# Attention of a batch's last head moved into the next batch's first hops: a loop body of 32 hops in place of 36

## The chip, the cores and the metric

One core of one Trainium2 chip runs the program. The metric is the device time of one execution in microseconds; the time before is 14306.55 us, the median of three runs (14304.7 to 14318.11).

## What is computed

An eight-layer network on x of shape (64, 128, 128): 64 batches of 128 nodes with 128 features. Every layer is added to x after a layer norm. For this change the last layer matters, a product-key memory with eight heads and causal attention:

```python
q = (x @ Wq).reshape(b, n, HEADS, DIM) * DIM ** (-0.5)
kv_scores, indices = _pk(x, Wq_pk, pk_keys)          # top 16 of 16384 keys per row and head, with weights
k = jnp.einsum('bnhk,bnhkd->bnhd', kv_scores, keys_table[ind])
v = jnp.einsum('bnhk,bnhkd->bnhd', kv_scores, values_table[ind])
sim = jnp.where(causal, jnp.einsum('bihd,bjhd->bhij', q, k), neg)
out = jnp.einsum('bhij,bjhd->bhid', softmax(sim), v)
return out.transpose(0, 2, 1, 3).reshape(b, n, HEADS * DIM) @ Wo
```

The layers ahead of it are a graph layer and a four-expert layer gated by a graph attention over 524288 edges (its edge pass takes the first 3.5 ms and is not touched), multi-head attention, a routed feed-forward layer, a graph convolution, an eight-expert layer, and a last graph layer.

## The kernel before, in words

All that the change touches lies in `later_layers` (L1189), which starts at about 3568 us of the span. Five engines run their own streams, written out by hand and joined by semaphores (`wait`). Each stream is a loop over bodies b = 0 to 65 (`run`, L1268; bodies 0 to 2 are written out, 3 to 63 are a hardware loop, 64 and 65 are written out). A body works on three batches at once:

- **front(b)**: the layers of batch b up to the similarities with the product keys, cut into 36 pieces. Pieces 0 to 6 are the four-expert layer, 7 to 13 the attention, 14 to 18 the routed layer, 19 and 20 the convolution, 21 to 30 the eight-expert layer (23 to 30 add one expert each on VectorE), 31 to 33 the last graph layer (its product with the adjacency, its first and its second weight), 34 and 35 the transpose and the four similarity matmuls of 128x512.
- **choice(b - 1)**: the top 16 of the keys and their weights (`choose`, L2026), on VectorE but for one exponential, in hops 1 to 20.
- **back(b - 2)** (PE L1512, ScalarE L1698, VectorE L2100): for head h in hops 4h to 4h + 3, the gathered rows are weighed into keys and values by matmuls with diagonal matrices (`gathered_products`, four of sixteen rows a hop, into kT_ps and v_ps), and at the same time head h - 1 attends: similarity and mask (q = 0), exponential and its transpose (q = 1), product with the values (q = 2), product with Wo and addition to x_cur (q = 3). So hops 0 to 3 only weigh head 0, and hops 32 to 35 (h = 8) only attend for head 7; there the sum goes to xo, which SP stores.

`hop_by_hop` (L1291) sets the order on each engine: in every hop first one piece of the front, then the back's quarter, then a part of the choice. In body 0 VectorE and ScalarE also work off a second pass of the gates (`gate_columns(1)`, 21 pieces), from hop `GATE_HOP` = 15 on; its first piece waits for POOL's last state gathers.

```python
for hop in range(HOPS):
    if front:
        assert next(front, "end") != "end"
    if back:
        back(hop // 4, hop % 4)
    if choice and 1 <= hop <= 20:
        choice((hop - 1) // 5, (hop - 1) % 5)
```

The diagonals of a head's first eight rows are made by VectorE at q = 2 of the head before (L2086), the other eight by ScalarE at q = 0, after the attention's exponential (L1709). POOL (L1330) gathers 128 row sets per batch into a ring of two heads; a slot of head n comes free when the products of head n - 2 are done (`diag_used`), and the index of each half batch must have been copied (L2024). SP loads the routed weights and the adjacency of batch b, and at the end of the body stores the output of batch b - 2. At the end of a body VectorE copies the second half of the index and the next batch's input into x_cur (L2140).

Of the kernel before, what the change touches and what calls it, by code (L numbers as in the profile page):

```python
# [10 lines left out]
B, N, D = 64, 128, 128  # L11
# [26 lines left out]
HOPS = 4 * (HEADS + 1)  # L38
# [1150 lines left out]
def later_layers(nc, io, m):  # L1189
# [21 lines left out]
    with ExitStack() as c:  # L1211
# [55 lines left out]

        def run(eng, body, own=None, links=0):  # L1268


            turns(eng, B, lambda b: body(b, True, not isinstance(b, int) or b > 0, not isinstance(b, int) or b > 1),
                  own, links, peeled=3)
            body(B, False, True, True)
            body(B + 1, False, False, True)
# [14 lines left out]
        GATE_HOP, GATE_MARKS = 15, (5, 11, 17)  # L1289

        def hop_by_hop(front, choice, back, extra=None):  # L1291

            for hop in range(HOPS):
                if front:
                    assert next(front, "end") != "end"
                if back:
                    back(hop // 4, hop % 4)
                if choice and 1 <= hop <= 20:
                    choice((hop - 1) // 5, (hop - 1) % 5)
                if extra and hop >= GATE_HOP:  # L1300
                    extra(hop - GATE_HOP)
            assert not front or next(front, "end") == "end"

        @block.sync
        def _(sp):
# [5 lines left out]
            def body(b, front, choice, back):  # L1311
                if front:
                    wait(sp, S["routed_used"], b)
                    e = sp.value_load(routed_expert[0:1, bass.ds(b, 1)], min_val=0, max_val=16)
                    for l in range(2):
                        sp.dma_start(routed[:, 2 * l:2 * l + 2, :],
                                     experts[bass.ds(e, 1), :, l, :, :].rearrange("o p k c -> (o p) k c"))\
                            .then_inc(S["routed_in"], 16)
                    wait(sp, S["conv_made"], 2 * b)
                    sp.dma_start(adjT[:, :], io["adjT"][bass.ds(b, 1), :, :].rearrange("o n d -> (o n) d"))\  # L1320
                        .then_inc(S["adj_in"], 16)
                if back:
                    wait(sp, S["out_tile"], b - 1)
                    sp.dma_start(io["out"][bass.ds(b - 2, 1), :, :].rearrange("o n d -> (o n) d"), xo[:, :])\
                        .then_inc(S["stored"], 16)
            run(sp, body)
            sp.wait_ge(S["stored"], 16 * B)
# [28 lines left out]
        def _(pe):  # L1356
# [155 lines left out]
            def back(batch, h, q):  # L1512

                n = HEADS * batch + h
                attend, weigh = h >= 1, h < HEADS
# [12 lines left out]
                if attend and q == 3:  # L1528
                    wait(pe, S["out_ready"], n)
                    pe.matmul(att_ps[:, D:2 * D], oT_mem[:, :], mem_wo[:, h - 1, :], start=True, stop=True)\  # L1530
                        .then_inc(S["out_y"], 1)
                if weigh and q == 3:
                    wait(pe, S["zH_ready"], batch + 1)

                    wait(pe, S["acc_made"], n if h == 0 else n - 1)
# [14 lines left out]
            run(pe, body)  # L1550


        @block.scalar
        def _(act):
# [143 lines left out]
            def back(batch, h, q):  # L1698
                n = HEADS * batch + h
                attend, weigh = h >= 1, h < HEADS  # L1700
# [38 lines left out]
            run(act, body)  # L1739


        @block.vector
        def _(dve):
# [356 lines left out]
            def back(batch, h, q, has_choice):  # L2100
                n = HEADS * batch + h
                attend, weigh = h >= 1, h < HEADS
# [7 lines left out]
                if h + 1 < HEADS and q == 2:  # L2110
# [3 lines left out]
                if attend and q == 3:  # L2114
                    wait(dve, S["out_y"], n)
                    if h == HEADS:
                        wait(dve, S["stored"], 16 * batch)
                    else:
                        wait(dve, S["q_made"], n + 1)
                    out = xo if h == HEADS else x_cur  # L2120
# [3 lines left out]
                    if h == HEADS:  # L2124
                        dve.sem_inc(S["out_tile"], 1)

            def body(b, has_front, has_choice, has_back):
# [7 lines left out]
                if has_choice:  # L2135
# [3 lines left out]
                    plain()  # L2139
                    link(dve.tensor_copy(x_cur[:, :], x_all[:, bass.ds(b - 1, 1), :].rearrange("p o d -> p (o d)")))  # L2140
            run(dve, body, own, VECTOR_LINKS)


# [62 lines left out]
```

## Time and profile before

| | before |
|---|---|
| median of 3 runs | 14306.55 us (14304.7 to 14318.11) |
| the profiled execution's own time | 14303.78 us |
| its span, first to last instruction | 14302.0 us |
| mean granted TensorE clock | 0.819 |
| busy: PE, VectorE, ScalarE, POOL | 9259.7 (65%), 9118.2 (64%), 5633.5 (39%), 10191.9 us (71%) |

Times are microseconds from the start of the span, durations of single instructions nanoseconds where the view says so. PE is TensorE's matmuls, DVE VectorE, ACT ScalarE, POOL GpSimd, SP SyncE. L1348 is line 1348 of the kernel. A number in square brackets is the idle time of the engine ahead of an instruction, with what ended it; "issue" is idle time for which the profile shows no cause. A float32 matmul shows as two or four records that overlap, and their ends are modelled.

### The profile page before, as it was taken

To read this page: it belongs to the slowest core of one execution; us is meant where nothing else is said; L and a number is where in the kernel's file an instruction comes from. 1 tells how busy PE (TensorE), PEld (TensorE's weight loads), DVE (VectorE), ACT (ScalarE), POOL (GpSimd) and SP (SyncE) were. 2 spreads that over 40 slices of the span, in tenths; PEclk is the share of its full clock that TensorE was granted. 3 is DMA by queue.
4 is the path that set the end of the run, shared out by engine and by line. 5 is a ranking of instruction groups with operands and counts; after the bars stand their busy time and mean duration, and the time that the engine had idled before them with its cause. 6 is when DMAs were issued, how large, how long until landed. Compare 5 with 4: busy or idle time off the path is not lost.

```text
span 14302.0 us, 237581 instructions
## 1 busy us (share of the span) xinstructions
PE 9259.7 (65%) x66479; PEld 8096.4 (57%) x66479; DVE 9118.2 (64%) x34430; ACT 5633.5 (39%) x15166; POOL 10191.9 (71%) x10520
## 2 busy tenths in 40 slices
PE   0466650000677777777777877777777777777775
PEld 0355540000566666666666766666666666666665
DVE  9877763333666666666666666666666666666663
ACT  0133320000344444444444444445444444444442
POOL 0377777777477777777777777777777777777777
PEclk9876665555698888888888888888888888888887
DMA  5000012222133333333333333333333333333333
GB/s 208 7 6 6 7 30 20 22 23 24 47 108 109 108 108 107 108 107 108 107 108 107 108 109 107 107 107 108 108 108 107 107 107 107 109 108 108 107 107 100
DMA packets 584717, 1256.44 MB, mean 88 GB/s; under 512 B 207145, under 2 KB 309050, under 8 KB 574652
## 3 DMA queue, kind: packets, MB, share of 16 engines
q0 software_dynamic: 466976, 1089.02, 28.3%
q1 hardware_dynamic: 107132, 140.66, 2.9%
q8 instruction: 577, 9.45, 0.3%
q10 hardware_dynamic: 9504, 12.98, 0.3%
q14 instruction: 528, 4.33, 0.1%
HBM read 1153.16 MB, written 88.80 MB: 87 GB/s over the span
## 4 chain that ended last, share of the span: by engine, by line
DVE 34%; PE 18%; issue 13%; POOL 6%; ACT 4%; DVEq 1%; DMA 0%; POOLq 0%; ACTq 0%; PEldq 0%
POOL ring L1348 6%; PE kT_ps L1507 4%; PE v_ps L1508 4%; DVE diag L2086 4%; DVE pair_sum L2057 2%; DVE pair_sum L2061 2%; DVE found L2063 2%; DVE vals_i L2014 2%; DVE rest L2013 2%; DVE vals_i L2016 2%; PE wide L1372 1%; DVE best_i L2014 1%; PE wide L1488 1%; DVE vals L2012 1%; PE wide L1381 1%
## 5 line engine op out<-in xcount | busy, mean ns | idle before, releaser
L1348 POOL DMA_INDIRECT ring<-in_memory,index x8192 | 7892.8, 963 | 2766.5 <-issue 2390.6
L1507 PE MATMUL kT_ps<-diag,ring 128*128 128x128 f32 x16384 | 3518.9, 300 | 127.8 <-DMA ring<-in_memory,index 127.6
L1508 PE MATMUL v_ps<-ring,diag 128*128 128x128 f32 x16384 | 3500.1, 298 | 33.4 <-issue 33.0
L1507 PEld LDWEIGHTS kT_ps<-diag,ring 128*128 128x128 f32 x16384 | 2852.9, 218 | 189.5 <-DMA ring<-in_memory,index 122.2
L1508 PEld LDWEIGHTS v_ps<-ring,diag 128*128 128x128 f32 x16384 | 2815.0, 215 | 0.0
L834 POOL DMA_INDIRECT sorted_src<-moved,place x1120 | 1165.3, 1040 | 908.8 <-DVE place L746 580.9
L1709 ACT ACTIVATE diag<-ident,mem_w 128x128 f32<-128x128 f32 x4096 | 1244.7, 386 | 0.2 <-issue 0.2
L923 POOL DMA_INDIRECT rows<-node_table,index x1056 | 998.8, 946 | 342.7 <-issue 332.4
L2086 DVE TENSOR_SCALAR diag<-ident,mem_w 128x128 f32<-128x128 f32 x4096 | 881.9, 304 | 221.7 <-PE v_ps L1508 185.6
L1003 PE MATMUL ends_ps<-ident,ends 128*32 128x128 f32 x3 | 0.8, 412 | 1403.2 <-DVEq L1159 1403.2
L1772 DVE SCALAR_TENSOR_TENSOR x<-wide,w_exp,x 128x128 f32<-128x128 f32 x512 | 178.6, 349 | 1114.0 <-PE wide L1364 1113.6
L1003 PEld LDWEIGHTS ends_ps<-ident,ends 128*32 128x32 f32 x3 | 0.3, 121 | 1403.6 <-DVEq L1159 1403.5
L1721 ACT ACTIVATE qT_mem<-att_ps 128x128 f32<-128x128 f32 x512 | 141.9, 277 | 1610.3 <-DVE x_cur L2121 1551.9
L1381 PE MATMUL wide<-moe_w,hT 128*128 128x128 f32 x3072 | 518.6, 294 | 190.5 <-ACT hT L1569 187.0
L1359 PE MATMUL small<-ident,z 128*128 128x128 f32 x256 | 111.3, 435 | 787.7 <-DVE z L1760 787.7
L1569 ACT ACTIVATE hT<-wide,moe_b 128x128 f32<-128x128 f32 x1536 | 479.5, 364 | 343.6 <-PE wide L1372 339.6
L1557 ACT ACTIVATE std<-mv,eps_ln 128x1 f32<-128x1 f32 x512 | 150.7, 294 | 1055.6 <-DVE mv L1757 1054.8
L1381 PEld LDWEIGHTS wide<-moe_w,hT 128*128 128x128 f32 x3072 | 425.1, 200 | 228.9 <-ACT hT L1569 224.3
L1372 PE MATMUL wide<-zT,moe_w 128*128 128x128 f32 x3072 | 533.3, 300 | 28.6 <-ACT zT L1561 0.7
L1569 ACT ACT_TABLE_LOAD x380 | 487.5, 1283 | 163.1 <-PE wide L1372 157.4
L1703 ACT ACTIVATE e_mem<-masked,m_mem 128x128 f32<-128x128 f32 x512 | 205.5, 401 | 837.4 <-DVE m_mem L2106 829.2
L1359 PEld LDWEIGHTS small<-ident,z 128*128 128x128 f32 x256 | 45.8, 179 | 832.0 <-DVE z L1760 824.2
(469 smaller groups left out, 21709.0 us busy)
## 6 DMA issues: line engine op xcount, KB each, us to landing
ring<-in_memory,index POOLq DMA_INDIRECT x8192
running<-zero_row SPq DMA_DIRECT2D x48, 1024.0 KB, 26.3
routed<-in_route_wr SPq DMA_DIRECT2D x128, 257.0 KB
sorted_src<-moved,place POOLq DMA_INDIRECT x1120, 2.2
rows<-node_table,index POOLq DMA_INDIRECT x1056, 2.9
segment_first<-zero_row SPq DMA_DIRECT2D x16, 1024.0 KB, 18.0
running<-state ACTq DMA_DIRECT2D x66, 192.0 KB, 2.4
adjT<-in_adjT SPq DMA_DIRECT2D x128, 64.0 KB
```

Source lines behind the costliest of these rows:

```text
L834: pool.indirect_dma_start(out=m["sorted_src"], out_offset=bass.IndirectOffsetOnAxis(ap=place[:, q, l:l + 1], axis=0), in_=moved[:, q, l:l ...
L923: pool.indirect_dma_start(out=rows[:, q, t, :], out_offset=None, in_=m["node_table"], in_offset=bass.IndirectOffsetOnAxis(ap=index[:, q, t ...
L1348: pool.indirect_dma_start(out=ring[:, (h % 2) * TOP + k, :], out_offset=None, in_=io["memory"], in_offset=bass.IndirectOffsetOnAxis(ap=ind ...
L1372: last = pe.matmul(wide[e % 2][:, half * D:(half + 1) * D], w1[:, e, half * D:(half + 1) * D], zT[:, :], start=True, stop=True)
L1381: pe.matmul(y, hT[:, p % 2, half * D:(half + 1) * D], w2[:, p, half, :], start=(half == 0), stop=False)
L1507: pe.matmul(kT_ps[:, 0:D], row[:, 0:D], d, start=(k == 0), stop=(k == TOP - 1))
L1508: last = pe.matmul(v_ps[:, 0:D], d, row[:, D:2 * D], start=(k == 0), stop=(k == TOP - 1))
L1569: last = act.activation(hT[:, e % 2, half * D:(half + 1) * D], wide[e % 2][:, half * D:(half + 1) * D], ACT.Gelu, bias=b1[:, 2 * e + half: ...
L1709: last = act.activation(diag[:, 1, (k - HALF) * P:(k - HALF + 1) * P], ident[:, :], ACT.Copy, scale=mem_w[:, h * TOP + k:h * TOP + k + 1])
L2013: step(lambda v, r, o, i: dve.match_replace(r, o[:, 0:8], v, -3.0e38), lambda v, r, o, i: dve.max_index(i[:, 0:8], o[:, 0:8], v))
L2014: lambda v, r, o, i: dve.max_index(i[:, 0:8], o[:, 0:8], v))
L2086: last = dve.tensor_scalar(diag[:, 0, k * P:(k + 1) * P], ident[:, :], mem_w[:, h * TOP + k:h * TOP + k + 1], None, ALU.mult)
```

## The change

The body has 32 hops. Head 7 of batch b - 3 attends in hops 0 to 3 of body b, beside the weighing of head 0 of batch b - 2; after the last body each engine does the four quarters of the last batch's head 7 by themselves. The front keeps its 36 pieces: hops 25, 27, 29 and 31 take two, one right after the other, ahead of the back's quarter. So pieces 25 and 26 share hop 25, 28 and 29 hop 27, 31 and 32 hop 29, 34 and 35 hop 31. On VectorE the copy of the next input into x_cur moves from the end of the body into hop 3, behind the addition into xo. On SP the store moves behind the adjacency's load, and stores batch b - 3. The second gate pass of body 0 starts at hop 11.

```diff
--- before.py
+++ after.py
@@ -35,7 +35,7 @@
 
 HEADS, TOP, KEYS, RING, HALF = 8, 16, 128, 32, 8
 MHA_HEADS, HID, EXP0, EXP2 = 8, 2 * D, 4, 8
-HOPS = 4 * (HEADS + 1)
+HOPS, DOUBLE_HOPS = 4 * HEADS, (25, 27, 29, 31)
 GATED_FIRST, EARLY_STATES = 1, 20
 
 WEIGHTS = {
@@ -1265,6 +1265,12 @@
         rows_in = [sem(f"rows_in{j}", c) for j in range(4)]
         block = c.enter_context(nc.Block())
 
+        def attends(batch, h):
+            return h >= 1 or not isinstance(batch, int) or batch > 0
+
+        def weighs(batch):
+            return not isinstance(batch, int) or batch < B
+
         def run(eng, body, own=None, links=0):
 
 
@@ -1286,12 +1292,12 @@
         assert used_words <= RING * 2 * D
         gate_carried = diag[:, :, :].rearrange("p a c -> p (a c)")[:, 0:HI * NCH].rearrange("p (n c) -> p n c", c=NCH)
         gate_passes = (slice(0, GATED_FIRST), slice(GATED_FIRST, HI))
-        GATE_HOP, GATE_MARKS = 15, (5, 11, 17)
+        GATE_HOP, GATE_MARKS = 11, (5, 11, 17)
 
         def hop_by_hop(front, choice, back, extra=None):
 
             for hop in range(HOPS):
-                if front:
+                for _ in range(1 + (hop in DOUBLE_HOPS) if front else 0):
                     assert next(front, "end") != "end"
                 if back:
                     back(hop // 4, hop % 4)
@@ -1319,11 +1325,15 @@
                     wait(sp, S["conv_made"], 2 * b)
                     sp.dma_start(adjT[:, :], io["adjT"][bass.ds(b, 1), :, :].rearrange("o n d -> (o n) d"))\
                         .then_inc(S["adj_in"], 16)
-                if back:
-                    wait(sp, S["out_tile"], b - 1)
-                    sp.dma_start(io["out"][bass.ds(b - 2, 1), :, :].rearrange("o n d -> (o n) d"), xo[:, :])\
-                        .then_inc(S["stored"], 16)
+                if back and attends(b - 2, 0):
+                    store(b - 3)
+
+            def store(batch):
+                wait(sp, S["out_tile"], batch + 1)
+                sp.dma_start(io["out"][bass.ds(batch, 1), :, :].rearrange("o n d -> (o n) d"), xo[:, :])\
+                    .then_inc(S["stored"], 16)
             run(sp, body)
+            store(B - 1)
             sp.wait_ge(S["stored"], 16 * B)
 
         @block.gpsimd
@@ -1512,7 +1522,7 @@
             def back(batch, h, q):
 
                 n = HEADS * batch + h
-                attend, weigh = h >= 1, h < HEADS
+                attend, weigh = attends(batch, h), weighs(batch)
                 if attend and q == 0:
                     wait(pe, S["kv_ready"], n)
                     wait(pe, S["q_ready"], n)
@@ -1527,12 +1537,12 @@
                         .then_inc(S["out_made"], 1)
                 if attend and q == 3:
                     wait(pe, S["out_ready"], n)
-                    pe.matmul(att_ps[:, D:2 * D], oT_mem[:, :], mem_wo[:, h - 1, :], start=True, stop=True)\
+                    pe.matmul(att_ps[:, D:2 * D], oT_mem[:, :], mem_wo[:, (h - 1) % HEADS, :], start=True, stop=True)\
                         .then_inc(S["out_y"], 1)
                 if weigh and q == 3:
                     wait(pe, S["zH_ready"], batch + 1)
 
-                    wait(pe, S["acc_made"], n if h == 0 else n - 1)
+                    wait(pe, S["acc_made"], n - 1)
                     pe.matmul(att_ps[:, 0:D], mem_wq[:, h * D:(h + 1) * D], zH[:, :], start=True, stop=True)\
                         .then_inc(S["q_made"], 1)
                 if weigh:
@@ -1548,6 +1558,8 @@
             def body(b, has_front, has_choice, has_back):
                 hop_by_hop(has_front and front(b), None, has_back and (lambda h, q: back(b - 2, h, q)))
             run(pe, body)
+            for q in range(4):
+                back(B, 0, q)
 
 
         @block.scalar
@@ -1697,7 +1709,7 @@
 
             def back(batch, h, q):
                 n = HEADS * batch + h
-                attend, weigh = h >= 1, h < HEADS
+                attend, weigh = attends(batch, h), weighs(batch)
                 if attend and q == 0:
                     wait(act, S["sim_max"], n)
                     act.activation(e_mem[:, :], masked[:, :], ACT.Exp, bias=m_mem[:, :], accum_out=sum_mem[:, :])\
@@ -1737,6 +1749,8 @@
                     wait(act, S["zT"], 5 * b + 5)
                     act.activation(zH_next[:, :], zT[:, :], ACT.Copy).then_inc(S["zH_kept"], 1)
             run(act, body)
+            for q in range(4):
+                back(B, 0, q)
 
 
         @block.vector
@@ -2099,7 +2113,7 @@
 
             def back(batch, h, q, has_choice):
                 n = HEADS * batch + h
-                attend, weigh = h >= 1, h < HEADS
+                attend, weigh = attends(batch, h), weighs(batch)
                 if attend and q == 0:
                     wait(dve, S["sim_made"], n)
                     link(dve.tensor_tensor(masked[:, :], att_ps[:, D:2 * D], causal[:, :], ALU.add))
@@ -2107,22 +2121,26 @@
                 if attend and q == 1:
                     wait(dve, S["exp_mem"], n)
                     link(dve.reciprocal(inv_mem[:, :], sum_mem[:, :]))
-                if h + 1 < HEADS and q == 2:
+                if weigh and h + 1 < HEADS and q == 2:
                     weights_on_diagonals(n + 1, h + 1)
                 if h + 1 == HEADS and q == 2 and has_choice:
                     take_weights(batch + 1, True)
                 if attend and q == 3:
                     wait(dve, S["out_y"], n)
-                    if h == HEADS:
-                        wait(dve, S["stored"], 16 * batch)
-                    else:
+                    if weigh:
                         wait(dve, S["q_made"], n + 1)
-                    out = xo if h == HEADS else x_cur
+                    if h == 0:
+                        wait(dve, S["stored"], 16 * (batch - 1))
+                    out = xo if h == 0 else x_cur
                     dve.scalar_tensor_tensor(out[:, :], att_ps[:, D:2 * D], inv_mem[:, :], x_cur[:, :],
                                              ALU.mult, ALU.add).then_inc(S["acc_made"], 1)
                     wait(dve, S["acc_made"], n)
-                    if h == HEADS:
+                    if h == 0:
                         dve.sem_inc(S["out_tile"], 1)
+                if weigh and h == 0 and q == 3:
+                    plain()
+                    link(dve.tensor_copy(x_cur[:, :],
+                                         x_all[:, bass.ds(batch, 1), :].rearrange("p o d -> p (o d)")))
 
             def body(b, has_front, has_choice, has_back):
                 others = gate_columns(1) if isinstance(b, int) and b == 0 else None
@@ -2136,9 +2154,9 @@
                     copy_index(b - 1, 1)
                     if not has_back:
                         take_weights(b - 1, False)
-                    plain()
-                    link(dve.tensor_copy(x_cur[:, :], x_all[:, bass.ds(b - 1, 1), :].rearrange("p o d -> p (o d)")))
             run(dve, body, own, VECTOR_LINKS)
+            for q in range(4):
+                back(B, 0, q, False)
 
 
 # ---- launch: one core; the inputs laid out as the program reads them ----
```

## Rows read from the trace of the kernel before

**Rows 1.** The page, costliest groups: count | busy us, mean ns | idle us

```profile
L1348 POOL DMA_INDIRECT ring<-in_memory,index x8192 | 7892.8, 963 | 2766.5 <-issue 2390.6
```

**Rows 2.** Line 1348: POOL idle before it, who waited for it (us, times)

```profile
  issue: 2390.6, 7776
  PE v_ps L1508: 212.7, 415
...
  PE kT_ps L1507: 127.6, 22
```

**Rows 3.** Line 2121: durations min/median/max ns, first and last start in us

```profile
L2121 DVE SCALAR_TENSOR_TENSOR xo<-att_ps,inv_mem,x_cur x64: 349/350/352, 3979.1 to 14299.6; 128x128 f32<-128x128 f32 x64
```

**Rows 4.** Windows, busy PE PEld DVE ACT POOL, clock, DMA: seam, hops 1-20, 25-31

```profile
8074.92:8083.44 8.52, 2.17 (x19) 1.89 (x17) 1.99 (x9) 2.05 (x7) 6.62 (x7) 0.84 0.64 186
8083.44:8188.00 104.56, 80.61 (x526) 72.69 (x526) 90.54 (x366) 47.47 (x141) 79.08 (x81) 0.88 0.36 102
...
8201.20:8226.00 24.80, 24.11 (x189) 21.91 (x187) 8.10 (x33) 15.21 (x41) 18.77 (x20) 1.00 0.38 107
```

**Rows 5.** Windows: end of hop 31, old tail (two), start of hop 1

```profile
8059.82:8062.10 2.28, 2.28 (x23) 2.28 (x21) 1.70 (x9) 0.55 (x2) 1.85 (x2) 1.00 0.39 111
8062.10:8068.70 6.60, 3.48 (x18) 2.40 (x17) 2.37 (x9) 4.87 (x11) 4.77 (x7) 0.87 0.36 101
8068.70:8074.92 6.22, 6.22 (x11) 2.73 (x11) 0.00 (x0) 2.07 (x4) 4.72 (x5) 0.59 0.41 110
8083.44:8087.20 3.76, 3.71 (x18) 3.71 (x19) 2.58 (x16) 1.84 (x7) 2.84 (x3) 0.50 0.41 114
```

**Rows 6.** Timeline over the seam between two bodies, VectorE, ScalarE and TensorE

```profile
8075.34 0.35 DVE L2121 SCALAR_TENSOR_TENSOR xo<-att_ps,inv_mem,x_cur 128x128 f32<-128x128 f32 x1 [6.91 <-PE att_ps L1530]
...
8076.24 0.23 DVE L2140 COPY x_cur<-x_all 128x128 f32 x1
...
8079.77 0.23 DVE L1884 COPY x<-x_all 128x128 f32 x1 [3.30 <-issue]
...
8082.28 0.18 DVE L1757 BATCH_NORM_AGGREGATE mv<-stats 128x2 f32<-128x6 f32 x1 [1.88 <-issue]
8082.49 0.29 ACT L1557 ACTIVATE std<-mv,eps_ln 128x1 f32<-128x1 f32 x1 [6.40 <-DVE mv L1757]
...
8083.28 0.48 DVE L2012 MAX8 vals<-sims 128x8 f32<-128x128 f32 x2
8083.49 0.48 PE L1359 MATMUL small<-ident,z 128*128 128x128 f32 x1 [6.02 <-DVE z L1760]
...
8087.42 1.82 DVE L2086 TENSOR_SCALAR diag<-ident,mem_w 128x128 f32<-128x128 f32 x8 [1.09 <-PE v_ps L1508]
```

**Rows 7.** Timeline at the start of head 2: mask, exponential, its first reader

```profile
8098.62 0.29 DVE L2105 TENSOR_TENSOR masked<-att_ps,causal 128x128 f32<-128x128 f32 x1
...
8099.27 0.40 ACT L1703 ACTIVATE e_mem<-masked,m_mem 128x128 f32<-128x128 f32 x1 [3.14 <-DVE m_mem L2106]
...
8099.81 0.33 PE L1523 MATMUL att_ps<-ident,e_mem 128*128 128x128 f32 x1 [1.28 <-ACT e_mem L1703]
```

**Rows 8.** Timeline of hop 32: a small matmul of the last head

```profile
8062.99 0.45 PE L1519 MATMUL att_ps<-kT,qT_mem 128*128 128x128 f32 x2
```

**Rows 9.** Timeline of hops 24 and 25: diagonals, expert 3 on PE, its gelu

```profile
8037.05 2.43 ACT L1709 ACTIVATE diag<-ident,mem_w 128x128 f32<-128x128 f32 x8
...
8037.52 0.61 PE L1372 MATMUL wide<-zT,moe_w 128*128 128x128 f32 x4
...
8038.91 0.33 PE L1523 MATMUL att_ps<-ident,e_mem 128*128 128x128 f32 x1
...
8040.79 0.62 ACT L1569 ACTIVATE hT<-wide,moe_b 128x128 f32<-128x128 f32 x2
```

**Rows 10.** Timeline of body 0 on VectorE: hop 11, and the gate pass

```profile
3616.41 0.29 DVE L1918 TENSOR_TENSOR o_mha<-small,inv 128x128 f32<-128x128 f32 x1 [3.71 <-PE small L1413]
...
3624.97 0.42 DVE L1790 TENSOR_TENSOR ring<-ring,has_edges 128x252 f32<-128x252 f32 x1 [4.60 <-issue]
```

## The prediction

> **What bounds the kernel now.** I first asked the page for the most loaded engine. POOL leads with 71% of the span, and nearly all of it in the attention phase is one line, the gather of rows into the ring [rows 1]. The view of that line splits its idle time: 2390.6 us in front of 7776 gathers is issue, 0.307 each, and 212.7 in front of 415 waits for PE's products to free a ring slot [rows 2]. Those 415 would pay 0.307 anyway (127 us), so POOL really stands still for 85 us, 1.3 per batch. PE in its turn waited for a gather 22 times [rows 2]. So POOL is nearly full but does not set the pace: (14299.6 - 3979.1)/63 = 163.8 us from one batch's last addition to the next [rows 3], against POOL's own (7892.8 + 8192 x 0.307)/64 = 162.6. This is the lid on any gain: 1.3 us per batch, some 85 us in all.
>
> Next the windows over one batch, cut at changes of the limit [rows 4]. Across the loop's seam nothing is full. In hops 1 to 20 VectorE is busy 90.54 of 104.56 us, the rest short gaps between linked operations: VectorE sets that stage, because the choice (top 16) runs there. In hops 25 to 31 PE is busy 24.11 of 24.80: PE sets that stage. In hops 32 to 35 PE still works 3.48 of 6.60 and then 6.22 of 6.22 us, at granted clocks of 0.87 and 0.59 [rows 5]. So the four hops that go are not empty; most of their time is the layers' own matmuls, which stay.
>
> **The change, part by part.** Instructions per batch stay the same; what moves is who waits.
>
> *Head 7's attention beside hops 0 to 3.* Its VectorE work stood in hops 32 to 35, where VectorE idled 6.91 us for PE [rows 6]. Now it stands before and inside the stage that VectorE sets. In hop 0, after the norm, come the mask and the maximum; in hop 1 VectorE waits for ScalarE's exponential, and behind this wait stands the whole choice, which today starts as the norm ends (8083.28) [rows 6]. From the mask's start to PE's use of the exponential takes 8099.81 - 8098.62 = 1.19 us [rows 7]; with the reciprocal and a table load that may end late I take 1.6. Of that VectorE gets back part of the 1.09 it now idles for hop 1's products [rows 6], which themselves come later, since PE's transpose of the exponentials now stands before them: I take 0.4, between 0 and 1.1. In hop 3 come the addition into xo and the copy of the input: 8075.34 to 8076.47 today with the index copy between [rows 6], 0.9 without it. Sum +2.1 us, bounds +1.4 and +2.7. As VectorE is full to hop 20, nothing there takes it back. PE and ScalarE have room beside it.
>
> *The seam.* The copy of the input leaves it (0.23 and its link), and the last addition now waits for one more matmul, the next query (about 0.4): I take 0; bounds -0.3 and +0.4. The refill after the loop's branch, 3.30 us of "issue" before the first VectorE operation and 1.88 before the third, stays [rows 6].
>
> *Four doubled hops.* Today's tail from the last product to the last similarity matmul is 6.60 + 6.22 = 12.8 us [rows 5]. Of its 3.48 busy PE microseconds before the similarities, three small matmuls of the old head take about 0.45 each [rows 8], so the layers' part is 2.1 + 6.2 = 8.3, and it stays. Hop 31's own last matmuls, 2.28 us [rows 5], now come behind the similarities and fill the seam, where PE idles 6.02 us today [rows 6]: -2.3. But a doubled hop has no products between its two pieces to cover the answer of ScalarE. Hop 25: the second expert piece needs the first one's gelu, which stands behind eight diagonal copies and a table load, 8037.05 to 8041.41, while PE began at 8037.52, needs 1.39 us for a whole piece (to 8038.91) and some 0.45 for the next one's first half: idle 2.1 [rows 9]. Hop 27: the gelu comes in time, 0. Hop 29: the second matmul of the last graph layer needs ScalarE's copy of the first, queued behind hop 28's exponential and again 2.43 us of diagonals [rows 9]; counted from the norm's end, 0.6 for mask and maximum, 0.6 for the exponential, 2.4 and 0.3, against 0.8 of matmuls: idle 3.1. Hop 31: transpose, copy, similarities: 0.5. Idle 5.7, less 0.4 of an old wait for a gelu that goes. So 8.3 + 5.3 - 2.3 = 11.3 for 12.8: -1.5 if the similarities run as today. They run at a granted clock of 0.59 [rows 5], after a tail in which PE stood idle nearly half the time; with full clock they take 3.7, and the sum is -4.0. Against that, hop 29's idle can drop the clock a little earlier, under products that PE's own speed sets: a fall costs 1.9 (3.76 us at 0.50) to 2.6 (what the similarities lose) [rows 5]. I take one fall, 2.4, because hop 29's 3.1 us of idle are nearest to today's tail, which has 6.60 - 3.48 = 3.1 and shows one: -1.6, bounds -4.0 (none) and +1.0 (two).
>
> *Queues.* SP's store moves from the body's end to behind the adjacency load; it waits there for hop 3, and the next transfer behind it waits for hop 18 anyway. POOL's program is unchanged. Its second batch head may start once hop 29 has used the slot, which stays ahead of need, and its ring wait at hop 1 stays the same: 0.
>
> *Start.* The second gate pass in body 0 moves from hop 15 to hop 11. VectorE reached that wait 4.60 us early and went on at 3624.97; at hop 11 (3616.41) it stops before the work it did until 3620.37 (3624.97 less 4.60) [rows 10]: +4 us once. The last four hops after the last body repeat the old ones: 0.
>
> **Sum.** +2.1 + 0 - 1.6 = +0.5 us in each of 62 bodies, 31 us, and 4: the profiled execution took 14303.78 (span 14302.0; the median of the runs shown is 14306.55), so 14338. A measurement of this kernel can tell 0.2%, 28.6 us, from no change; the forecast lies on that border.
>
> **Rivals.** (1) Faster: the clock holds through hops 25 to 31. For it: PE is fuller there than in today's tail. Against: an idle stretch of 3.1 us in hop 29. Then -4.0 + 2.1 = -1.9, of which POOL lets 1.3 to 1.35 through: 14303.8 - 84 + 4 = 14224. It decides from a tail gain over 2.1.
> (2) Slower, the clock falls twice: hop 25's 2.1 us idle lets it fall too, at 1.9 more: +2.4 per body, 149 us: 14457. For it: two of three stages show a clock under 0.9 [rows 4]. Against: PE is full on both sides of that gap.
> (3) ScalarE late at the seam. Today it has 6.40 us idle there [rows 6]; with hop 31's key and value copies behind the similarities it has about 3.6. Should its stream need VectorE's 3.30 + 1.88 = 5.2 after the branch, the first norm comes 1.6 later: +2.1 per body, 14438. The Trainium skill, page Runtime: NRT & Kernel Launch, section Instruction fetch mechanics, says that a taken branch out of the fetched pages makes an engine wait for the target page; VectorE's two gaps agree, no row shows ScalarE's.
>
> **Chances.** Forecast 0.40 (its own range 14285 to 14385: 0.02 faster, 0.20 same, 0.18 slower); rival 1 0.35; rival 2 0.15; rival 3 0.10 (0.02 of it same). Together faster 0.37, same 0.22, slower 0.41. The low end takes in rival 1 and a little less gather time, 14205; the high end rival 3 and half of rival 2, 14450.
>
> **What would show it.** Right: the choice's first maximum starts 1 to 2 us later after the norm; PE idles about 2 us for the gelu of the fourth expert and 3 us for the graph layer's copy; the similarities run nearer 3.7 us; hops 1 to 20 last 2 us longer. Rival 1 shows as a granted clock of 1.00 from hop 25 on and POOL's ring waits near their 0.307; rival 2 as a low clock in hops 25 to 28; rival 3 as "issue" before ScalarE's first standard deviation. The prediction is wrong if VectorE does not carry the 2.1 us through hop 20, or if hop 29's order costs PE nothing.

## The result, and the profile after

The changed kernel takes 14290.19 us in the median of 20 runs (14274.3 to 14310.49), the kernel before 14316.25 beside it (20 runs, 14299.93 to 14335.01): ratio 0.9982, interval 0.9976 to 0.9989. It is faster by 0.18%, where 14338 was forecast. The profiled execution took 14286.96 us, with a span of 14285.2 and a mean granted clock of 0.82.

The first view is that of the gather into the ring, the line that nearly fills POOL: durations in ns, then the start of its first and its last gather, then its idle time by what ended it and who waited for it (us, times).

```profile
L1358 POOL DMA_INDIRECT ring<-in_memory,index x8192: 940/946/1470, 3806.3 to 14264.7; - x200
...
  issue: 2440.7, 7897
  PE v_ps L1518: 117.1, 294
...
  PE kT_ps L1517: 115.1, 16
```

Read it as an account. From the first gather to the last, POOL's time is the gathers' busy time, an issue of 0.305 us ahead of each of 8191 (2498 us; e3 below shows 2400.3 in 7874), and whatever else it stood still. That last part is 2440.7 + 117.1 - 2498 = 60 us, 0.93 per batch; before it was 2390.6 + 212.7 - 2498 = 105 us, 1.65 per batch [rows 2]. So 45.5 us of stall go, the gathers take 8.8 more (7901.6 by the page for 7892.8 [rows 1]), and the first one starts 19.7 later, by the same line of the kernel before:

```profile
L1348 POOL DMA_INDIRECT ring<-in_memory,index x8192: 940/946/1469, 3786.6 to 14281.8; - x200
```

Together -17.0 us, as the two profiled executions differ (14286.96 against 14303.78). Every run of this study is read by these terms: when POOL starts, and how long it stands.

Where the 45.5 us come from is to be seen at the seam between two bodies. Timeline of VectorE, ScalarE and TensorE; columns are start, duration, and in brackets the idle time ahead with what ended it.

```profile
7924.77 0.27 ACT L1737 ACTIVATE v_mem<-v_ps 128x128 f32<-128x128 f32 x1
...
7926.59 0.23 DVE L1898 COPY x<-x_all 128x128 f32 x1 [3.00 <-issue]
...
7927.32 0.18 DVE L1771 BATCH_NORM_AGGREGATE mv<-stats 128x2 f32<-128x6 f32 x1
7927.53 0.29 ACT L1569 ACTIVATE std<-mv,eps_ln 128x1 f32<-128x1 f32 x1 [1.95 <-DVE mv L1771]
...
7928.47 0.77 PE L1529 MATMUL att_ps<-kT,qT_mem 128*128 128x128 f32 x2 [4.00 <-issue]
...
7928.94 0.35 DVE L1774 TENSOR_SCALAR z<-x,mv,rstd 128x128 f32<-128x128 f32 x1 [0.91 <-DVE rstd L1773]
...
7930.80 0.49 DVE L2026 MAX8 vals<-sims 128x8 f32<-128x128 f32 x2 [0.20 <-DVE inv_mem L2123]
...
7935.69 1.07 DVE L2100 TENSOR_SCALAR diag<-ident,mem_w 128x128 f32<-128x128 f32 x5 [1.83 <-PE v_ps L1518]
```

Three things differ from [rows 6]. VectorE's second idle stretch, ahead of the aggregation, is gone, and only 0.91 us ahead of z is left. The similarities take 3.70 us, not 6.22 [rows 5]. And TensorE, which waited there for z before, now idles 4.00 us with "issue", although the keys and values that its first matmul needs were copied by 7925.04 (7924.77 + 0.27). Such idle time, for which the view names no cause, is called a stand from here on. The windows from that matmul on and at the similarities show the granted clock, the number ahead of the last two: 0.50, which is the 1.2 GHz level, after the stand, and 1.00, the 2.4 GHz level, at the similarities. Over bodies 5 to 59 the granted clock in the 4.93 us from that matmul on is 0.52 on average.

```profile
7918.54:7922.24 3.70, 3.70 (x10) 1.79 (x11) 1.31 (x7) 1.79 (x3) 2.79 (x4) 1.00 0.35 104
...
7928.47:7933.40 4.93, 4.93 (x22) 4.88 (x23) 3.37 (x18) 3.87 (x13) 3.71 (x5) 0.50 0.39 111
```

The tail has the two TensorE gaps that were forecast, for the fourth expert's gelu and for the graph layer's copy:

```profile
7891.60 0.71 PE L1391 MATMUL wide<-moe_w,hT 128*128 128x128 f32 x4 [1.84 <-ACT hT L1581]
...
7912.39 0.71 PE L1485 MATMUL wide<-aT,gin_w 128*128 128x128 f32 x4 [2.77 <-ACT aT L1648]
```

Per body, as means of bodies 5 to 59 in the two profiled executions: from the similarities' end to the copy of x 4.98 before and 4.47 after; copy to z 4.53 and 2.72; z to the half-index copy of hop 20 104.48 and 108.24; from there to the similarities' end 50.1 and 48.1; in all 164.1 and 163.5.

### The profile page after: what moved, and what is told of

It is laid out like the page before. It is cut to its first block, busy times and chain, and to the rows that moved or that the text cites. A ratio compares the mean times of both kernels' runs of the same rounds, so it can differ in the third digit from the quotient of the medians.

```text
span 14285.2 us, 237522 instructions
## 1 busy us (share of the span) xinstructions
PE 9290.5 (65%) x66479; PEld 8244.8 (58%) x66479; DVE 9124.3 (64%) x34430; ACT 5542.9 (39%) x15103; POOL 10203.3 (71%) x10520
## 3 DMA queue, kind: packets, MB, share of 16 engines
q8 instruction: 577, 9.45, 0.3%
q14 instruction: 528, 4.33, 0.1%
## 4 chain that ended last, share of the span: by engine, by line
DVE 33%; PE 24%; issue 10%; ACT 5%; POOL 2%; DVEq 1%; DMA 0%; ACTq 0%; PEldq 0%; POOLq 0%
PE kT_ps L1517 6%; PE v_ps L1518 6%; DVE diag L2100 4%; DVE pair_sum L2071 2%; DVE pair_sum L2075 2%; DVE found L2077 2%; ACT diag L1721 2%; DVE vals_i L2028 2%; PE wide L1382 2%; DVE rest L2027 2%; PE wide L1391 2%; PE wide L1498 2%; DVE vals_i L2030 2%; POOL ring L1358 1%; PE wide L1374 1%
## 5 line engine op out<-in xcount | busy, mean ns | idle before, releaser
L1358 POOL DMA_INDIRECT ring<-in_memory,index x8192 | 7901.6, 965 | 2734.0 <-issue 2440.7
L1517 PE MATMUL kT_ps<-diag,ring 128*128 128x128 f32 x16384 | 3629.8, 308 | 119.9 <-DMA ring<-in_memory,index 115.1
L1518 PE MATMUL v_ps<-ring,diag 128*128 128x128 f32 x16384 | 3603.7, 307 | 0.0
L1517 PEld LDWEIGHTS kT_ps<-diag,ring 128*128 128x128 f32 x16384 | 2934.8, 224 | 151.1 <-DMA ring<-in_memory,index 117.7
L1518 PEld LDWEIGHTS v_ps<-ring,diag 128*128 128x128 f32 x16384 | 2924.9, 223 | 0.0
L1529 PE MATMUL att_ps<-kT,qT_mem 128*128 128x128 f32 x1024 | 272.1, 351 | 587.6 <-ACT v_mem L1737 336.7
L1382 PE MATMUL wide<-zT,moe_w 128*128 128x128 f32 x3072 | 562.6, 312 | 19.8 <-ACT zT L1573 1.3
L1529 PEld LDWEIGHTS att_ps<-kT,qT_mem 128*128 128x128 f32 x1024 | 167.9, 206 | 670.5 <-ACT v_mem L1737 387.9
```

What stands on the lines that cost most here:

```text
L1358: pool.indirect_dma_start(out=ring[:, (h % 2) * TOP + k, :], out_offset=None, in_=io["memory"], in_offset=bass.IndirectOffsetOnAxis(ap=ind ...
L1382: last = pe.matmul(wide[e % 2][:, half * D:(half + 1) * D], w1[:, e, half * D:(half + 1) * D], zT[:, :], start=True, stop=True)
L1517: pe.matmul(kT_ps[:, 0:D], row[:, 0:D], d, start=(k == 0), stop=(k == TOP - 1))
L1518: last = pe.matmul(v_ps[:, 0:D], d, row[:, D:2 * D], start=(k == 0), stop=(k == TOP - 1))
L1529: pe.matmul(att_ps[:, D:2 * D], qT_mem[:, :], kT[:, :], start=True, stop=True)\
```

## The experiments

All in one table first. "Ring" is the time per batch from the first gather to the last (their starts, divided by 8191, times 128), "stall" POOL's idle time beyond 0.305 per gather, per batch, both from the view of the gather's line as above. The last two columns are mean idle times per body: TensorE's stand ahead of its first matmul of a body (before and in e1 that matmul waits for z, in e3 and e5 to e7 for ScalarE), and VectorE's second stretch, ahead of the aggregation or, marked z, ahead of z. The trace of e3 is of the slowest of its five executions, 14244.06.

| run | median us | ratio to before, interval | ring | stall | TensorE | VectorE's second |
|---|---|---|---|---|---|---|
| before | see above | 1 | 164.01 | 1.65 | none | 2.78 |
| after | 14290.19 | 0.9982 (0.9976 to 0.9989) | 163.43 | 0.93 | 4.18 | 0.84 z |
| e1 | 14270.08 | 0.9966 (0.9954 to 0.9978) | 163.33 | 0.49 | none | none |
| e2 | 14296.76 | 0.9986 (0.9977 to 0.9995) | 163.52 | 0.55 | 4.36 | 1.76 |
| e3 | 14202.70 | 0.9919 (0.9905 to 0.9932) | 162.61 | 0.01 | none | 0.31 z |
| e4 | 14301.14 | 0.9988 (0.9979 to 0.9997) | 163.66 | 1.24 | 4.36 | none |
| e5 | 14213.12 | 0.9928 (0.9915 to 0.9942) | 162.32 | 0.00 | none | none |
| e6 | 14214.44 | 0.9929 (0.9916 to 0.9943) | 162.35 | 0.00 | none | 1.74 |
| e7 | 14208.42 | 0.9927 (0.9914 to 0.9941) | 162.47 | 0.00 | none | none |
| e8 | 14325.80 | 0.9999 (0.9990 to 1.0008) | 163.96 | 1.63 | 1.44 | 0.84 z |
| e9 | 14249.39 | 0.9943 (0.9931 to 0.9955) | 162.64 | 0.02 | 1.44 | 0.85 z |
| e10 | 14296.98 | 0.9974 (0.9966 to 0.9983) | 163.64 | 0.90 | 4.32 | 0.94 z |

**e1 and e2: does VectorE's second stretch hang on where the code lies?** Both add only column memsets of a spare tile at VectorE's very start, thousands of microseconds ahead of the loop:

```diff
         def _(dve):
             own = Steps(dve, s_dve)
+            for k in range(70):
+                dve.memset(spare[:, k:k + 1], 0.0)
```

> The kernel before, with 70 one-column memsets more on VectorE at the very start, so that its loop body begins 70 instructions later in VectorE's code; nothing else. Theory (VectorE's second idle stretch at the seam, 1.88 us of issue ahead of the aggregation, hangs on where the loop's first instructions lie in the code): the stretch goes, x copy to z falls from 4.5 to about 2.7 us, the period falls by 0.8 to 1.8 us (GpSimd leaves only 1.3 free), the time by 50 to 110 us, to a ratio of 0.992 to 0.997. Rival (the stretch went with something that the change itself did to the seam): the stretch stays, ratio 0.999 to 1.001.

> The changed kernel with 5 such memsets, which puts VectorE's loop body back to where it began in the kernel before; nothing else. Theory: the second idle stretch of about 1.9 us comes back ahead of the aggregation, and the period rises by 1 to 1.9 us, the time by 60 to 115 us over the changed kernel: ratio to the kernel before 1.002 to 1.006. Rival (the seam got shorter for another reason): no stretch, ratio 0.997 to 0.999 as the changed kernel has.

In e1, which is the kernel before otherwise, the stretch is gone. Its seam, to be held against [rows 6]:

```profile
7925.17 0.39 DVE L1887 COPY x<-x_all 128x128 f32 x1 [3.65 <-issue]
7925.66 0.29 DVE L1758 BATCH_NORM_STATS2 stats<-x 128x6 f32<-128x128 f32 x1
7926.06 0.18 DVE L1760 BATCH_NORM_AGGREGATE mv<-stats 128x2 f32<-128x6 f32 x1
...
7926.80 0.34 DVE L1763 TENSOR_SCALAR z<-x,mv,rstd 128x128 f32<-128x128 f32 x1
7927.07 0.48 DVE L2015 MAX8 vals<-sims 128x8 f32<-128x128 f32 x2
```

From the copy's start to z's end it takes 1.9 us on average where it took 4.5, and 70 instructions that do nothing make the kernel 0.34% faster, more than the change under study does. The ratio lies in the theory's range. The period does not: it falls by 0.68 us, for 0.8 to 1.8, because from z to the half-index copy of hop 20 VectorE takes 1.7 us longer (106.2 for 104.5). In e2 the stretch comes back in part, 1.76 us for the 2.78 of the kernel before; the view of the aggregation's line, idle time by what ended it, in us and times (167.0 in 60 in the kernel before):

```profile
L1774 DVE BATCH_NORM_AGGREGATE mv<-stats x512: 181/182/184, 3582.6 to 13973.8; 128x2 f32<-128x6 f32 x171
...
  issue: 105.8, 60
```

That much was expected; the time was not. e2 should have lost 60 to 115 us and is not told from the changed kernel (0.9986 against 0.9982). z came 0.9 us later, and VectorE's wait for hop 1's products became 1.2 us shorter (1.67 to 0.47 on average). So in the changed kernel VectorE is not what ends last at the seam; TensorE is. From the copy of x to hop 20's half-index copy e2 is even 0.8 us shorter than the changed kernel (110.2 for 111.0), and from hop 25 to the end of the similarities 0.9 longer (35.7 for 34.8), at a mean granted clock of 0.92 for 0.94. The theory that the layout makes the stretch stands on the traces; that the stretch costs the changed kernel time does not.

**e3: TensorE's stand.** The similarities of hop 31 are issued behind the read, so that between them and the branch there is no wait of the attention (`late` is set for TensorE alone):

```diff
-                for _ in range(1 + (hop in DOUBLE_HOPS) if front else 0):
+                last = late and front and back and hop == HOPS - 1
+                for _ in range(1 + (hop in DOUBLE_HOPS and not last) if front else 0):
                     assert next(front, "end") != "end"
                 if back:
                     back(hop // 4, hop % 4)
+                if last:
+                    assert next(front, "end") != "end"
```

> The changed kernel, with TensorE's similarities of hop 31 issued behind the read of hop 31 in place of ahead of it, so that its sequencer waits for nothing between them and the loop's branch. Theory (the 4.0 us in which TensorE stands at the start of a body are its own code fetch, shown because the waits and semaphore of hop 31 stop the sequencer just ahead of the branch): the fetch goes beside the 3.7 us of similarities again, TensorE's first work of the body starts 2 to 4 us earlier, VectorE's wait for the products ahead of the hop-2 diagonal falls from 1.7 to about 0.9 us and the period by 0.4 to 1.0 us (GpSimd is nearly full by then): 25 to 65 us less than the changed kernel, ratio 0.9940 to 0.9965. Rival (TensorE stands there for its operands, or nothing waits for it): the period stays within 0.2 us of the changed kernel's, ratio 0.997 to 0.9995.

The stand is gone, the clock behind the seam is 0.96 on average for 0.52, and the gain is larger than the theory's: 14202.70, 0.9919 for 0.9940 to 0.9965. The edit also puts hop 31's products ahead of the 3.7 us of similarities; its share of the gain was not separated. TensorE's first matmul of the body now waits 1.19 us, for ScalarE, and what follows is the sign of another regime: in the gather's view POOL stands for nothing (2400.3 + 98.1 = 2498.4), and TensorE waits for gathers 272 times, not 16 as after or 22 as before [rows 2].

```profile
L1361 POOL DMA_INDIRECT ring<-in_memory,index x8192: 941/949/1470, 3816.4 to 14222.5; - x200
...
  issue: 2400.3, 7874
...
  PE v_ps L1521: 98.1, 317
...
  PE kT_ps L1520: 612.0, 272
```

```profile
7906.77 0.49 PE L1532 MATMUL att_ps<-kT,qT_mem 128*128 128x128 f32 x2 [1.19 <-ACT v_mem L1740]
```

**e4 and e5: the start.** Gate pieces from hop 15 again, two of them in each of hops 28 to 31; e4 on the changed kernel, e5 on e3:

```diff
-        GATE_HOP, GATE_MARKS = 11, (5, 11, 17)
+        GATE_HOP, GATE_MARKS = 15, (5, 11, 17)
-                if extra and hop >= GATE_HOP:
-                    extra(hop - GATE_HOP)
+                for k in range(1 + (hop >= 28) if extra and hop >= GATE_HOP else 0):
+                    extra(hop - GATE_HOP + max(hop - 28, 0) + k)
```

> The changed kernel with the gate pieces of body 0 started in hop 15, as in the kernel before, two pieces in each of hops 28 to 31; the steady state is the same. Theory (body 0 takes 13 us longer since the pass begins in hop 11, where VectorE waits for marks and transfers of the pass): the stretch from body 0's first copy of x to the first ring gather falls from 231.5 to 217 to 224 us, and the time by 8 to 14 us: ratio 0.9970 to 0.9980. Rival (the 13 us come from the attention's new place in body 0): the stretch stays at 229 to 233 us, ratio as the changed kernel's, 0.9975 to 0.9990.

> The kernel of e3 (similarities behind the read of hop 31) with the gate pieces of body 0 begun in hop 15, as in e4. Theory (e3's steady state is bound by GpSimd alone, whose gathers stood without a stall, and the gate pass only shifts the first gather): the first ring gather comes 6 to 12 us earlier after body 0's first copy of x than in e3 (231 to about 223 us), the period stays at 162.4 to 162.9 us, and the time is 5 to 14 us under e3's 14202.7: ratio 0.9905 to 0.9917. Rival (in e4 the steady state lost what the start gained, by where VectorE's loop begins or by the clock, so it is lost here too): ratio 0.9917 to 0.993.

From body 0's copy of x to the first gather it took 218.5 us before, 231.5 after, 223.4 in e4, 231.0 in e3 and 223.2 in e5: hop 11 costs 8 of the 13 us, as expected. The times did not follow. In e4 the ring's stall rose by 0.3 us per batch, 20 us in all, though nothing in the loop differs but its place in the code (two instructions earlier on VectorE; its second stretch is gone altogether). The loss lies in the tail: from hop 25 to the end of the similarities a body takes 35.5 us for 34.8, at a mean granted clock of 0.92 for 0.94; why the clock falls there more often is open. e5's ratio, 0.9928, lies in the rival's range, yet e5 is not told from e3. So the rival, that the steady state gives the start back, has e4 for it; in e5 the ring has no stall to show it.

**e6: is POOL the bound in e3?** e3 with e2's five memsets.

> The kernel of e3 with the 5 memsets of e2, which lengthen VectorE's stretch from the copy of x to z by about 0.9 us per body. Theory (GpSimd is the bound now, the other engines wait for its rows): the 0.9 us are swallowed, ring gathers still show no stall, the period stays at 162.4 to 162.9 us, ratio 0.9912 to 0.9928. Rival (VectorE's seam sets the period and GpSimd only looks full): the period rises by 0.7 to 0.9 us, 45 to 57 us in all, ratio 0.995 to 0.996.

VectorE's second stretch is back at 1.74 us, but its copy to z grows only from 3.16 to 3.54 us, less than the 0.9 meant, and the ring does not notice: 162.35 us per batch, stall 0.00. POOL is the bound there.

**e7: half of the change alone.** The last head's attention in the next body, 36 hops, no doubled hop, and the gate pass from hop 15 as before:

```diff
-HOPS, DOUBLE_HOPS = 4 * HEADS, (25, 27, 29, 31)
+HOPS, DOUBLE_HOPS = 4 * HEADS + 4, ()
-                if back:
+                if back and hop < 4 * HEADS:
```

> The changed kernel with 36 hops, one piece of the layers in each: the last head's attention stays beside the next batch's hops 0 to 3, and hops 32 to 35 have pieces of the layers and no attention; gate pieces from hop 15. This is the first half of the change alone. Theory (TensorE's fetch at the seam costs the changed kernel its gain, and it hides here, since the similarities end the body with no wait of the attention between them and the branch; the doubled hops themselves carry little): TensorE stands under 1.5 us at the seam, the period falls to 162.5 to 163.2 us, ratio 0.991 to 0.995. Rival (the gain of the change sits in the doubled hops, and the last head's attention beside hops 0 to 3 costs 2 to 4 us per body): the period is 164.5 to 166 us, ratio 1.002 to 1.012.

The theory holds: 0.9927, the ring at POOL's own pace without one doubled hop. TensorE has 4 hops of layers alone ahead of the branch and never stands with "issue" at the seam. So a doubled hop is not needed for the gain. Together with e3 this says that hop 31's, which put waits of the attention behind the similarities, is what cost.

**e8, e9, e10: useless work.** If the stand is code that has not come yet, matmuls handed over ahead of the branch must be free. e8 adds three to the changed kernel; e9 adds 16 small ones at the start of the stage as well, which only move TensorE's loop in its code; e10 has those 16 alone.

```diff
                 hop_by_hop(has_front and front(b), None, has_back and (lambda h, q: back(b - 2, h, q)))
+                for k in range(3 if has_front and has_back else 0):
+                    pe.matmul(small[:, :], zT[:, :], w_sim[:, k, :], start=True, stop=True)
```

> The changed kernel with three 128x512 matmuls more on TensorE at the end of each body, behind hop 31's last wait, whose result nothing reads: by the similarities' 0.86 us each 2.6 us of useless work per body, with no wait between it and the loop's branch. Theory (the 4.0 us stand at the seam is TensorE's code fetch, which goes on while matmuls already handed over are worked off): the stand shrinks by the 2.6 us, to 1.0 to 1.8 us, TensorE's first attention matmul of the body comes no later, and the time is that of the changed kernel or, if the busier engine keeps its clock at the seam, up to 50 us lower: ratio 0.9945 to 0.9990. Rival (TensorE stands for something of another engine's, or the fetch begins only when its queue is empty): the stand stays near 4 us behind the useless work, the period rises by 1.5 to 2.6 us, ratio 1.004 to 1.010.

> The kernel of e8 (2.6 us of useless matmuls ahead of the branch) with 16 more matmuls on TensorE at the start of the attention stage, so that its loop body begins 16 matmuls later in TensorE's code. Theory (the 1.5 to 2.4 us in which e8's TensorE stood without a wait at the ninth matmul record of the body is the fetch of the next stretch of code, and its place hangs on where the loop begins, as on VectorE): that stand goes, VectorE's wait ahead of the hop-2 diagonal falls from 3.5 to 0.5 to 1.7 us, and the time falls by 40 to 110 us under e8's: ratio 0.992 to 0.997, useless work and all. Rival (the useless matmuls themselves, or a wait behind them, hold the products up): the stand stays, ratio 0.999 to 1.001.

> The changed kernel with the 16 matmuls of e9 and no useless work in the body. Theory (TensorE's first fetch, 4.0 us, is exposed here whatever the layout; only the second lies elsewhere, and at half clock TensorE hardly ran into it): the stand at the seam stays at 3.9 to 4.3 us, the 0.3 to 0.6 us that some bodies show some 14 records later goes, the time moves by under 0.1%: ratio 0.9970 to 0.9990. Rival (the whole loss at the seam is layout, on TensorE as on VectorE): the stand falls under 2 us, ratio 0.992 to 0.996.

In e8 the first half of the theory came true: the stand fell from 4.18 to 1.44 us, and the first matmul starts 2.0 us after VectorE's copy of x (1.9 without the useless work), so it comes no earlier. The time did not follow: 0.9999. The views of two lines on TensorE, the first matmul's and the products', show why: a second stand of 118.8 / 60 = 1.98 us has come up inside the products, where nothing is waited for.

```profile
L1529 PE MATMUL att_ps<-kT,qT_mem x1024: 272/348/582, 3856.2 to 14314.5; 128*128 128x128 f32 x171
...
  issue: 86.7, 60
...
L1518 PE MATMUL v_ps<-ring,diag x16384: 274/275/583, 3844.7 to 14313.4; 128*128 128x128 f32 x200
...
  issue: 118.8, 60
```

e9 takes that away by layout alone, and the kernel with 2.6 us of useless work per body is faster than the changed kernel: 0.9943 against 0.9982. Its first stand stays at 1.44 (86.6 / 60), the second is gone, VectorE's wait ahead of the diagonal is down to 0.15, and TensorE runs the same stretch as above at a granted clock of 1.00, with 40 matmul records in 4.93 us for 22 (idle times of its first matmul, and the window from it on, followed by the same window of e10):

```profile
L1532 PE MATMUL att_ps<-kT,qT_mem x1024: 273/348/582, 3861.2 to 14234.8; 128*128 128x128 f32 x171
...
  issue: 86.6, 60
```

```profile
7909.75:7914.68 4.93, 4.93 (x40) 4.69 (x41) 3.60 (x20) 3.49 (x13) 3.71 (x5) 1.00 0.39 111
7931.41:7936.34 4.93, 4.93 (x23) 4.93 (x24) 3.13 (x17) 4.01 (x13) 3.71 (x5) 0.50 0.40 111
```

e10 is as expected: the first stand is there with this layout too (4.32), the time that of the changed kernel. e9 and e10 differ in the useless work alone, and in both the first matmul starts 2.0 to 2.1 us after the copy of x. So e9's gain over e10 is not an earlier start; it is the clock. From the first matmul on, over bodies 5 to 59, it is 0.52 in the changed kernel and in e10, 0.78 in e8 and 1.00 in e9, and hop 2's diagonal starts 7.4 us after the copy of x in e9, 9.0 in e10.

**The fetch itself.** The page lists the transfers of code by queue, with packets, MB and share. They are 16.4 KB (9.45 / 577) on one queue and 8.2 (4.33 / 528) on the other:

```profile
q8 instruction: 577, 9.45, 0.3%
q14 instruction: 528, 4.33, 0.1%
```

In windows of half a microsecond around a seam, the view of DMA shows when they come (the times are starts of windows; later packets are left out). Which engine a queue serves is not named; the first goes with TensorE's stands, the second with VectorE's.

| run | q8 packet | TensorE meanwhile | q14 packets | VectorE then |
|---|---|---|---|---|
| before | 8070.0, 8073.5, 8077.5 | similarities 8068.70 to 8074.92 | 8077.5, 8080.0 | copy of x 8079.77, aggregation 8082.28 |
| e1 | 7915.5, 7919.0, 7923.0 | similarities 7913.94 to 7919.97 | 7923.0, 7927.0 | copy of x 7925.17, aggregation 7926.06 |
| after | 7925.5, 7928.5 | idle 7924.47 to 7928.47 | 7924.5, 7927.0 | copy of x 7926.59, z 7928.94 |
| e3 | 7903.0, 7906.0 | similarities 7901.88 to 7905.58 | 7903.5, 7906.0 | copy of x 7905.63 |
| e8 | 7934.5, 7938.0 | useless work; stands end 7937.54 and 7940.61 | 7933.0, 7935.5 | copy of x 7935.25 |

Over bodies 5 to 59, before, after and in e1, e2, e4 and e8 to e10, VectorE's copy of x starts 1.9 to 2.4 us behind the start of the last q14 packet ahead of it; in those of these runs where TensorE stands, its first matmul starts 2.6 to 3.5 us behind the last q8 packet. Before and in e1 the first two q8 packets fell under similarities, in e3 the first; in the changed kernel it came when TensorE had nothing left to do. In e1 the second q14 packet comes when the aggregation is done, and nothing stands for it; before, it comes ahead of the aggregation, which stands. That a stand is the wait for the packet rests on these times and on e1, e3 and e9. The Trainium skill, page Runtime: NRT & Kernel Launch, section Instruction fetch mechanics, says that a taken branch out of the fetched pages stalls the engine until the target page is there, and that pages otherwise come ahead of use; this trace agrees on both engines. The section's 16 KiB per block holds for q8 here; q14's packets are half of that.

## Why the prediction was wrong, point by point

- **Head 7's attention beside hops 0 to 3** (+2.1, bounds +1.4 and +2.7): z to the first maximum came as said, +1.7 for 1.6, and hop 3's addition and copy as +0.97 for 0.9. (The upper bound does not come out of the prediction's own terms, which give at most 1.6 + 0.9 = 2.5.) What failed in this term is the give-back of 0.4 at hop 1's products: VectorE's wait there grew by 0.8 (0.89 to 1.68), because TensorE stood for code and then ran at half clock. Over hops 0 to 20 the stage lost 3.8. In e3 the stand is gone and the wait is 0.59; in e9 the first matmul comes no earlier and the clock alone brings the wait to 0.15.
- **The seam** (0, "stays"): this is the step that failed and turned the sign. The refill's second part fell from 2.78 to 0.84 us and the copy-to-z path by 1.8, the seam with all its parts by 2.3. That the second part hangs on layout, with no line of the change meaning it, e1 shows from the one side and e2 from the other. The kernel before paid some 0.34% for its layout (e1), and the changed kernel does not, even where the stretch is put back (e2), since TensorE ends last there.
- **The refill was charged to the wrong engine.** Rival 3 had the mechanism, a branch whose target must be fetched, and put it on ScalarE, which waited for VectorE as before (1.95 ahead of the deviation). It came on TensorE, which idled 6.02 us for z [rows 6] and so could not show it before.
- **Four doubled hops** (-1.6, bounds -4.0 and +1.0): the gaps were there, 1.84 for 2.1, 2.77 for 3.1, 0.37 for 0.5. The term was mis-sized because the one fall of the clock did not meet the similarities: they ran at 1.00, and the stretch from hop 25 to their end fell by 2.7 us.
- **Start** (+4): 13 us, 8 of them by the hop of the gate pass (e4, e5); the other 5 stay open. The remaining 7 of the 20 us lie ahead of body 0, in code that the change does not touch; body 0 starts between 3568 and 3585 us in the runs here.
- **The lid** (1.3 us per batch, 85 us): 1.65, since part of the time that the profile calls issue, whatever is over 0.305 per gather, is stall too. The lid exists: e3, e5, e6, e7 and e9 all run on it.
- **Sum**: +0.5 per body was forecast, -0.55 measured: +3.8 for +2.1 in hops 0 to 20, -2.3 for 0 at the seam, -2.0 for -1.6 in the tail. e1 and e4 have no second stretch at all and ran beside the same executions of the kernel before: 14270 and 14301, which puts the change at +31 us where VectorE's layout costs neither, and the changed kernel's own 14290 at +20. That this is near the forecast's +35 is luck and not proof of its terms, since TensorE's stand, which no term has, is in it.

Left open: e3's profiled execution took 14244.06 and its four others 14198 to 14207, of which no trace is there; so e3, e5, e6 and e7 are not told apart. All four beat both kernels. Why the granted clock in the tail is lower in e2 and e4 than in the changed kernel is open too.

## What to carry to other kernels

At a loop's seam, look at every engine for what its sequencer has to do last: a wait or a semaphore between the last long piece of work and the branch lays the code fetch bare (4.2 us of stand after), and a long matmul behind that wait hides it (none in e3). Work that only fills the stand brings the next matmul no earlier; what it saved here was the clock (e9). Ask of a gain of some tenths of a per cent whether padding gives it too, before its cause is told. And where one engine is nearly full, write the time as its work, its fixed gap and its stall; an edit can gain the stall and no more.

## What the runs showed of the hardware that was not expected

- Two stands can follow a branch, not one: VectorE's copy of x waits 3.1 to 3.5 us per body in every run (184.6 / 60 after, 207.0 / 60 in e1), TensorE's bare stand is 4.2 to 4.4; a second stand of 1.8 to 2.8 us on VectorE (back with 5 instructions in e2, gone with 70 in e1), or 2.0 on TensorE (gone with 16 in e9), comes or goes with the code's place.
- 2.6 us of useless matmuls per body made a kernel 0.4% faster (e9 against the changed kernel), as they ran where TensorE stood; behind the seam the granted clock was 1.00 for 0.52 on average. Without the shift of 16 matmuls the same work gained nothing (e8, 0.9999).
- Sixteen gathers take 15.2 to 15.3 us for heads 0, 1 and 7 and 15.3 to 16.1 for heads 2 to 6 (means of bodies 4 to 59, in every run). After, POOL fetches heads 2 to 6 from 10 to 113 us after the copy of x, and VectorE's search of the top 16 ends with the half-index copy 111 us after it. What slows these gathers was not tried.
